# Attention scores on four 64-row by 64-column tiles of the matmul array in place of two 64-row by 128-column tiles

## The chip, the cores and the metric

The kernel runs on all 8 cores of one Trainium2 chip. Each core takes one of the 8 batch entries and shares nothing with the others. The metric is device microseconds of the slowest core.

## What is computed

Per batch entry, x is 2048 tokens by 1024 features. In short form:

```python
xn = layernorm(x)
q, k, v = xn @ Wq.T, xn @ Wk.T, xn @ Wv.T        # 16 heads of 64
attn = softmax((q @ k.T) / 8 * pmask)            # pmask: 1 inside a block of 8 places, else sigmoid(ipw)
s = attn @ v
h = relu(xn @ quantize(W1).T + b1)               # 4096 wide, ternary weights
g = silu(h @ quantize(W2).T + b2)
out = x + s * g
```

quantize() divides a weight matrix by the mean of its absolute values and rounds to -1, 0 or 1.

## The kernel before, in words

Everything on a core is written by hand for five instruction streams with semaphores between them. All tensors in SBUF are slices of one byte array, so the trace names every SBUF operand "arena" and every PSUM operand "PS"; the line number tells the steps apart. PSUM is eight banks of 128 partitions by 512 fp32 words.

**Three stages.** In the first, 16 blocks of 128 tokens are loaded, normalised, transposed by TensorE (`transposes`, L404) and multiplied with half of Wv (`v_first`, L413). The second is the attention with the feed-forward part woven in. The third, `TAIL`, is the rest of the feed-forward part, the product with the attention and the output.

**The attention loop.** `for g in range(NGR)` at the end of `tensor_program` runs 256 iterations. One iteration treats two blocks of 128 keys (`kc`) for one pair of heads (`hp`) and one block of 512 queries. On TensorE it issues, in this order:

1. `scores(g)` (matmuls on L456): for each of the two key blocks one matmul for each of the two heads. The stationary operand is 64 features by 128 keys of `kb`, the moving operand 64 features by 512 queries of `qb`. Head 0 lies on partitions 0 to 63, head 1 on 64 to 127, so the two matmuls sit on the upper and the lower half of the rows of the array. Each fills one PSUM bank of 128 keys by 512 queries. Key block 2j uses banks 0 and 1, key block 2j+1 banks 2 and 3. The second matmul of a key block adds one to `p_s`.
2. `pv(g - 1)` (L472): attention times values for the previous iteration, for each of two key blocks four matmuls of 128 rows by 32 columns, side by side in the array (a group of four that fills its columns).
3. sometimes `den(n)` (L490): row sums of the exponentials, one group of four such 128 x 32 matmuls.
4. `unit(SLOT[g])`: one piece of other work that the list `SLOT` puts there: a Q, K or V projection (L342, L371) or a piece of the feed-forward part (`F1`, `F2`, L342). Each is 32 matmuls of 128 x 32, that is eight groups of four, in bank 6 or 7. 252 of the 256 slots hold such a unit, two hold a tiny fp32 matmul for the quantisation threshold (L377), and two are empty.

So within an iteration every matmul but those of the scores has the tile shape 128 x 32. In the first and the third stage units use whole 128 x 128 tiles (L338, and L394 for the identity).

**Around the scores.** ScalarE (`exps`, L560) waits on `p_s` and turns the two banks of a key block into 1024 bf16 columns; `scores` waits on `a_exp` before it writes to the same banks again (L449), and `pv` waits on it too (L469). VectorE copies units out of PSUM (L645 to L679), adds exponentials (L713, L718) and quantises weights (L697, L702).

Before every matmul TensorE loads its stationary operand (a LDWEIGHTS instruction, shown as engine PEld on the same line).

Of the kernel before, what the change touches and what calls it, by code (L numbers as in the profile page):

```python
# [123 lines left out]
def build_nc():  # L124
# [17 lines left out]
    def at(off, cols, dtype):  # L142
        return arena[0:128, off:off + cols * (2 if dtype == BF16 else 4)].bitcast(dtype)
# [12 lines left out]
    kb = [at(o + 2 * T * i, T, BF16) for i in range(2)]  # L156
# [66 lines left out]
    def bank(i):  # L223
        return PS[:, 512 * i:512 * (i + 1)]
# [46 lines left out]
    def wait_out_of_psum(e, units):  # L271

        on_v = [EV_AT[u] for u in units if u not in ON_ACT]
        on_a = [EV_AT[u] for u in units if u in ON_ACT]
        if on_v:
            e.wait_ge(v_u, max(on_v))
        if on_a:
            e.wait_ge(a_u, max(on_a))
# [54 lines left out]
    def tensor_program(e):  # L333
# [97 lines left out]
        def scores(g):  # L431
            itp, j = g // 8, g % 8
            hp, qs = itp // TS, itp % TS
            if g == 0:
                e.wait_ge(a_xn, KC)
                e.wait_ge(a_v, KC)
            if j == 0:
                wait_out_of_psum(e, [("Q", itp)])
            if j % 2 == 0 and qs == 0:
                wait_out_of_psum(e, [("K", hp, j // 2)])  # L440
            q0, q1 = 256, 768
            step = None
            if j // 2 == qs:
                q0, step = (0, 512) if j % 2 == 0 else (256, 512)
            for kc in (2 * j, 2 * j + 1):
                gi = itp * KC + kc
                b = 2 * (kc % 2)
                if gi >= 2:
                    e.wait_ge(a_exp, gi - 1)  # L449
                for hh in range(2):  # L450
                    rows = slice(64 * hh, 64 * hh + 64)
                    if step is None:
                        rhs = qb[itp % 2][rows, q0:q1]
                    else:
                        rhs = qb[itp % 2].rearrange("p (b s c) -> p b s c", b=2, s=2)[rows, :, q0 // 256, :]
                    mm = e.matmul(bank(b + hh), kb[hp % 2][rows, kc * 128:(kc + 1) * 128], rhs,  # L456
                                  start=True, stop=True, tile_position=(64 * hh, 0))
                mm.then_inc(p_s, 1)

        def pv(g):  # L460
# [35 lines left out]
        for g in range(NGR):  # L496
            scores(g)
            if g >= 1:
                pv(g - 1)
            for n in DEN_AT.get(g, []):  # L500
                den(n)
            if SLOT[g] is not None:
                unit(SLOT[g])
# [356 lines left out]
```

## Time and profile before

| | before |
|---|---|
| median of 3 runs | 970.25 us (969.49 to 970.75) |
| profiled execution, its own time | 968.92 us |
| span of the profiled execution, slowest core | 967.3 us (cores: 965.1 to 967.3) |
| granted TensorE clock, mean of a core | 0.998 to 1.000 |
| TensorE matmul busy (PE) | 930.9 us, 96% |
| VectorE busy (DVE) | 758.8 us, 78% |
| ScalarE busy (ACT) | 627.5 us, 65% |
| matmuls, weight loads | 12524 each |

How to read it: the profiled execution is one run, its span goes from the first to the last instruction of the slowest core, and its own time is 1.6 us longer. Busy time is the union of a group's intervals, so matmuls that run side by side in the array are counted once. The interval of one matmul is far longer than its share of the array's time, since it holds the way through the array; how often one starts is what limits the engine. Clock 1.000 is the upper of its two levels, 2.4 GHz.

### The profile page before, as it was taken

To read this page: it belongs to the slowest core of one execution; us is meant where nothing else is said; L and a number is where in the kernel's file an instruction comes from. 1 tells how busy PE (TensorE), PEld (TensorE's weight loads), DVE (VectorE), ACT (ScalarE), POOL (GpSimd) and SP (SyncE) were. 2 spreads that over 40 slices of the span, in tenths; PEclk is the share of its full clock that TensorE was granted. 3 is DMA by queue.
4 is the path that set the end of the run, shared out by engine and by line. 5 is a ranking of instruction groups with operands and counts; after the bars stand their busy time and mean duration, and the time that the engine had idled before them with its cause. 6 is when DMAs were issued, how large, how long until landed. Compare 5 with 4: busy or idle time off the path is not lost.

```text
span 967.3 us, 32593 instructions; the slowest of 8 cores (965.1 to 967.3 us)
## 1 busy us (share of the span) xinstructions
PE 930.9 (96%) x12524; PEld 380.1 (39%) x12524; DVE 758.8 (78%) x1095; ACT 627.5 (65%) x739; POOL 27.4 (3%) x54
## 2 busy tenths in 40 slices
PE   2899999999999999999999999999999999999997
PEld 1443333333333333333333333333333333444443
DVE  3858879997788888888888888888788888732568
ACT  2566776777777777777777777777777775033322
POOL 0000000000000000000000000000000000100500
PEclk9999999999999999999999999999999999999999
DMA  8588696663110111121112110201110111631785
GB/s 211 145 228 258 238 297 207 228 222 113 35 45 26 44 47 46 45 46 45 28 43 46 46 46 25 62 30 46 35 46 25 45 46 46 170 114 66 207 286 183
DMA packets 30710, 100.71 MB, mean 104 GB/s; under 512 B 3680, under 2 KB 3680, under 8 KB 30304
## 3 DMA queue, kind: packets, MB, share of 16 engines
q1 hardware_dynamic: 20800, 75.56, 24.7%
q0 software_dynamic: 5152, 14.68, 7.4%
q10 hardware_dynamic: 4608, 8.39, 2.4%
q8 instruction: 104, 1.70, 0.7%
q14 instruction: 46, 0.38, 0.2%
HBM read 96.52 MB, written 8.39 MB: 108 GB/s over the span
## 4 chain that ended last, share of the span: by engine, by line
PE 86%; DVE 5%; DMA 4%; issue 3%; ACT 1%; DVEq 0%; SPq 0%; ACTq 0%
PE PS L342 41%; PE PS L472 14%; PE PS L456 13%; PE PS L338 11%; PE PS L371 3%; PE PS L490 2%; DMA arena<-xP 2%; DMA outT<-arena 2%; PE PS L413 2%; DVE arena L747 1%; ACT arena L560 1%; PE PS L404 1%; DVE arena L718 1%; DVE arena L683 0%; DVE arena L707 0%
## 5 line engine op out<-in xcount | busy, mean ns | idle before, releaser
L560 ACT ACTIVATE arena<-PS 128x1024 bf16<-128x1024 f32 x512 | 496.0, 1021 | 195.5 <-PE PS L456 195.5
L342 PE MATMUL PS<-arena 128*32 128x512 bf16 x7552 | 448.6, 379 | 1.1 <-DVE arena L667 1.1
L342 PEld LDWEIGHTS PS<-arena 128*32 128x32 bf16 x7552 | 203.2, 97 | 204.1 <-issue 1.8
L456 PE MATMUL PS<-arena 64*128 64x512 bf16 x1024 | 155.7, 381 | 2.8 <-ACT arena L560 2.6
L472 PE MATMUL PS<-arena 128*32 128x512 bf16 x2048 | 157.6, 384 | 0.3 <-DVE arena L707 0.3
L338 PE MATMUL PS<-arena 128*128 128x512 bf16 x672 | 151.2, 379 | 0.0
L713 DVE TENSOR_TENSOR arena<-arena 128x1024 bf16<-128x1024 bf16 x200 | 136.3, 681 | 0.4 <-ACT arena L560 0.4
L702 DVE SCALAR_TENSOR_TENSOR arena<-arena 128x1024 bf16<-128x1024 f32 x64 | 82.2, 1284 | 34.4 <-PE PS L338 24.8
L338 PEld LDWEIGHTS PS<-arena 128*128 128x128 bf16 x672 | 65.6, 98 | 79.3 <-issue 0.7
L667 DVE TENSOR_SCALAR arena<-PS,arena 128x512 bf16<-128x512 f32 x96 | 71.5, 746 | 17.6 <-PE PS L342 16.8
L718 DVE TENSOR_TENSOR arena<-arena 128x1024 bf16<-128x1024 bf16 x100 | 69.0, 690 | 7.8
L472 PEld LDWEIGHTS PS<-arena 128*32 128x32 bf16 x2048 | 31.6, 94 | 107.7 <-issue 107.3
L456 PEld LDWEIGHTS PS<-arena 64*128 64x128 bf16 x1024 | 29.9, 94 | 112.0 <-issue 111.6
L683 DVE TENSOR_REDUCE arena<-arena 128x1 f32<-128x2048 f32 x32 | 72.8, 2275 | 0.0
L596 ACT ACTIVATE arena<-PS,arena 128x512 bf16<-128x512 f32 x32 | 22.0, 687 | 51.9 <-PE PS L338 51.9
L679 DVE TENSOR_TENSOR arena<-arena,PS 128x512 bf16<-128x512 bf16 x64 | 43.6, 683 | 14.9 <-PE PS L342 10.1
L652 DVE TENSOR_SCALAR arena<-PS,arena 128x512 bf16<-128x512 f32 x32 | 24.0, 749 | 36.7 <-PE PS L342 36.1
L697 DVE TENSOR_SCALAR arena<-arena 128x1024 bf16<-128x1024 f32 x64 | 47.9, 748 | 0.8
L490 PE MATMUL PS<-arena 128*32 128x512 bf16 x424 | 41.4, 380 | 5.1 <-DVE arena L718 4.5
L605 ACT ACTIVATE arena<-PS 128x512 bf16<-128x512 f32 x32 | 19.1, 597 | 40.7 <-DVE arena L747 23.2
L571 ACT ACTIVATE arena<-arena 32x512 bf16<-32x512 f32 x64 | 39.7, 621 | 1.0
L413 PE MATMUL PS<-arena 128*128 128x512 bf16 x128 | 32.0, 396 | 4.7 <-DMA arena<-wvb 4.7
(51 smaller groups left out, 447.3 us busy)
## 6 DMA issues: line engine op xcount, KB each, us to landing
arena<-w1b SPq DMA_DIRECT2D x16, 1024.0 KB, 7.2
arena<-w1b SPq DMA_DIRECT2D x32, 512.0 KB, 3.7
arena<-w2b SPq DMA_DIRECT2D x16, 1024.0 KB, 7.4
arena<-w2b SPq DMA_DIRECT2D x32, 512.0 KB, 3.5
arena<-xP SPq DMA_DIRECT2D x16, 512.0 KB, 4.9
arena<-xT POOLq DMA_DIRECT2D x32, 256.0 KB, 10.0
outT<-arena ACTq DMA_DIRECT2D x32, 256.0 KB, 4.1
arena<-wvb POOLq DMA_DIRECT2D x2, 1024.0 KB, 14.8
```

The lines of the kernel that those rows point to most:

```text
L338: mm = e.matmul(out, stationary[:, c * 128:(c + 1) * 128], moving[c], start=(first and c == 0), stop=(c == 7))
L342: mm = e.matmul(out[32 * q:32 * q + 32, :], stationary[:, c * 128 + 32 * q:c * 128 + 32 * q + 32], moving[c], start=(first and c == 0), st ...
L413: mm = e.matmul(bank(2 + tc % 2), xn[:, c * T + tc * 128:c * T + (tc + 1) * 128], wv[0][:, c * 512:(c + 1) * 512], start=(c == 0), stop=(c ...
L456: mm = e.matmul(bank(b + hh), kb[hp % 2][rows, kc * 128:(kc + 1) * 128], rhs, start=True, stop=True, tile_position=(64 * hh, 0))
L472: mm = e.matmul(bank(4)[32 * q:32 * q + 32, :], vt[:, col:col + 32], pt[gi % PR][:, 512 * (q // 2):512 * (q // 2) + 512], start=(kc == 0), ...
L490: mm = e.matmul(bank(5)[32 * q:32 * q + 32, :], ones32[:], two[q // 2][:, 512 * (q % 2):512 * (q % 2) + 512], start=first, stop=last, tile ...
L560: e.activation(out=pt[gi % PR][:], in_=PS[:, b:b + 1024], func=AF.Exp, scale=0.125, bias=-4.0).then_inc(a_exp, 1)
L667: e.tensor_scalar(out=h[:, fc * T + ts * 512:fc * T + (ts + 1) * 512], in0=src, scalar1=b1r[:, qi * FCQ + fc:qi * FCQ + fc + 1], scalar2=0 ...
L683: e.tensor_reduce(out=gred[:, i:i + 1], in_=gam[i % GR][:], axis=AX.X, op=ALU.add, apply_absolute_value=True).then_inc(v_gam, 1)
L702: e.scalar_tensor_tensor(out=wz[n % QR][:], in0=stg[n % SR][:], scalar=thr[k][:, 0:1], in1=lt[:], op0=ALU.is_gt, op1=ALU.subtract).then_in ...
L713: e.tensor_tensor(out=tt[g % TR][:], in0=pt[(2 * g) % PR][:], in1=pt[(2 * g + 1) % PR][:], op=ALU.add).then_inc(v_t, 1)
L718: e.tensor_tensor(out=tt[g % TR][:], in0=tt[g % TR][:], in1=tt[(g + 1) % TR][:], op=ALU.add).then_inc(v_f, 1)
```

## The change

The change touches only the inner statement of `scores`. The 128 keys of a key block are split into two halves `c` of 64. Each half has a matmul of its own, with 64 features by 64 keys as the stationary operand and the same moving operand, on the column half `64 * c` of the array; it writes the partitions from `64 * c` of the same bank. A key block then takes four matmuls and four weight loads on four 64 x 64 tiles, where it took two of each on two 64 x 128 tiles. `p_s` is still raised once, by the last of them. Over the kernel there are 2048 score matmuls in place of 1024.

```diff
@@ -453,8 +453,10 @@
                         rhs = qb[itp % 2][rows, q0:q1]
                     else:
                         rhs = qb[itp % 2].rearrange("p (b s c) -> p b s c", b=2, s=2)[rows, :, q0 // 256, :]
-                    mm = e.matmul(bank(b + hh), kb[hp % 2][rows, kc * 128:(kc + 1) * 128], rhs,
-                                  start=True, stop=True, tile_position=(64 * hh, 0))
+                    for c in range(2):
+                        col = kc * 128 + 64 * c
+                        mm = e.matmul(bank(b + hh)[64 * c:64 * c + 64, :], kb[hp % 2][rows, col:col + 64], rhs,
+                                      start=True, stop=True, tile_position=(64 * hh, 64 * c))
                 mm.then_inc(p_s, 1)
```

## Rows read from the trace of the kernel before

**Rows 1.** The page: busy time by engine, and the chain that ended last.
```profile
PE 930.9 (96%) x12524; PEld 380.1 (39%) x12524; DVE 758.8 (78%) x1095; ACT 627.5 (65%) x739; POOL 27.4 (3%) x54
...
PE 86%; DVE 5%; DMA 4%; issue 3%; ACT 1%; DVEq 0%; SPq 0%; ACTq 0%
```

**Rows 2.** Busy time by stretch (us; engines, clock granted, DMA share, GB/s).
```profile
240.00:500.00 260.00, 257.46 (x4030) 101.06 (x4033) 218.26 (x336) 193.54 (x214) 2.64 (x5) 1.00 0.15 40
500.00:813.00 313.00, 310.91 (x4880) 122.25 (x4876) 263.75 (x409) 234.81 (x260) 2.64 (x5) 1.00 0.15 42
```

**Rows 3.** Chain in order of time, 500 to 506 us (start, us, what).
```profile
501.50 0.54 PE PS L456 x4
502.04 0.55 PE PS L472 x8
502.58 1.73 PE PS L342 x32
504.31 0.54 PE PS L456 x4
```

**Rows 4.** Groups by line (xcount | busy us, mean ns of one | idle before it).
```profile
L342 PE MATMUL PS<-arena 128*32 128x512 bf16 x7552 | 448.6, 379 | 1.1 <-DVE arena L667 1.1
L456 PE MATMUL PS<-arena 64*128 64x512 bf16 x1024 | 155.7, 381 | 2.8 <-ACT arena L560 2.6
L472 PE MATMUL PS<-arena 128*32 128x512 bf16 x2048 | 157.6, 384 | 0.3 <-DVE arena L707 0.3
```

**Rows 5.** Timeline of matmuls, narrow windows from 500.9 to 502.8 us (start, us, what).
```profile
500.89 0.61 PE L342 MATMUL PS<-arena 128*32 128x512 bf16 x8
...
501.11 0.39 PE L342 MATMUL PS<-arena 128*32 128x512 bf16 x4
...
501.43 0.39 PE L456 MATMUL PS<-arena 64*128 64x512 bf16 x2
501.66 0.38 PE L456 MATMUL PS<-arena 64*128 64x512 bf16 x2
...
501.96 0.40 PE L472 MATMUL PS<-arena 128*32 128x512 bf16 x4
...
502.19 0.39 PE L472 MATMUL PS<-arena 128*32 128x512 bf16 x4
502.41 0.39 PE L342 MATMUL PS<-arena 128*32 128x512 bf16 x4
```

**Rows 6.** The same view where 128 x 128 tiles meet the scores, 69 us.
```profile
69.29 0.38 PE L338 MATMUL PS<-arena 128*128 128x512 bf16 x1
69.60 0.39 PE L456 MATMUL PS<-arena 64*128 64x512 bf16 x2
```

**Rows 7.** The same view where 128 x 32 tiles meet 128 x 128, 816 us.
```profile
816.51 0.39 PE L472 MATMUL PS<-arena 128*32 128x512 bf16 x4
816.83 0.39 PE L338 MATMUL PS<-arena 128*128 128x512 bf16 x1
```

**Rows 8.** Weight loads of the fp32 threshold matmul, 139.7 to 139.9 us, one and two.
```profile
139.76 0.19 PEld L377 LDWEIGHTS PS<-arena 128*128 128x128 f32 x1 [0.42 <-issue]
139.76 0.30 PEld L377 LDWEIGHTS PS<-arena 128*128 128x128 f32 x2 [0.42 <-issue]
```

**Rows 9.** Weight loads of the transposes (128 x 128 bf16), one more in each window.
```profile
28.23 0.15 PEld L404 LDWEIGHTS PS<-arena 128*128 128x128 bf16 x2
...
28.23 0.21 PEld L404 LDWEIGHTS PS<-arena 128*128 128x128 bf16 x3
```

**Rows 10.** Groups of weight loads by line, columns as in the groups above.
```profile
L472 PEld LDWEIGHTS PS<-arena 128*32 128x32 bf16 x2048 | 31.6, 94 | 107.7 <-issue 107.3
L456 PEld LDWEIGHTS PS<-arena 64*128 64x128 bf16 x1024 | 29.9, 94 | 112.0 <-issue 111.6
```

**Rows 11.** What TensorE and ScalarE waited for (total us, times, longest us).
```profile
PE PS L490 <- DVE arena L718: 4.5, 7, 0.8
PE PS L456 <- ACT arena L560: 2.6, 5, 0.7
PE PS L342 <- DVE arena L667: 1.1, 1, 1.1
...
ACT arena L560 <- PE PS L456: 195.5, 251, 2.3
```

## The prediction

> **What bounds the kernel now.** I read the page first. TensorE is busy for 930.9 of 967.3 us and holds 86% of the chain that ended last [rows 1]. The busy time by stretch says the same of the attention loop alone: 568.4 of 573 us, at the upper clock level, with VectorE at 482 and ScalarE at 428 [rows 2]. So what an iteration costs is what TensorE takes for it, and a nanosecond more or less in each of the 256 iterations is 0.26 us of the time.
>
> The chain in order of time shows one iteration: 0.54 us of scores, 0.55 of attention times values, 1.73 of a unit, then the next scores 2.81 us after the first [rows 3]. 1.73 us is eight groups of four at 0.216, and the timeline shows that step between group starts where nothing changes: 500.89 to 501.11, 502.19 to 502.41, to the view's 10 ns [rows 5]. Two score pairs at 0.216 would take 0.43. The rest is at the two changes of tile shape. From the last unit group to the first score pair it is 0.32 us, not 0.22; from the second pair to the first group of L472 it is 0.30; and the first step behind each change is 0.23 (501.43 to 501.66, 501.96 to 502.19) [rows 5]. Together some 0.22 us of an iteration, or 56 us of the kernel, go to changing shape. The question is what four 64 x 64 tiles do to these steps.
>
> **The change, part by part.**
>
> *Array time of the scores.* A pair that fills both row halves steps in 0.22 to 0.23 us; so does a group of four that fills four column strips [rows 5]. The four new tiles fill the same cells and stream the same 512 columns. I take 0.216 a key block as now: nothing gained or lost. Both bounds: four tiles side by side as L472 has them (no cost), or the two column halves of a row half taking turns, 2 x 256 x 0.216 = 111 us more. I take the first, since the strips share their rows in the same way and still run together.
>
> *The changes of shape.* I compare changes of different kinds. 64 x 128 to 128 x 32 alters both sides: 0.30 [rows 5]. 128 x 128 to 64 x 128 alters only the rows: 0.31 [rows 6]. 128 x 32 to 128 x 128 alters only the columns: 0.32 [rows 7]. So each costs 0.09 to 0.10 above the step, whichever side alters and from small to large or back. 64 x 64 still differs from 128 x 32 on both sides, so both changes of an iteration remain, at 0.31 and 0.30. The page titled "TensorEngine Tiling (Array Packing)" of the Trainium skill says under Key Properties that changing the tiling mode drains TensorE; that rules for none of the two shapes.
>
> *What two more matmuls a key block add.* The matmuls of a group do not start together. Here the groups by line give a fine measure, since L456 and L472 both do two steps right behind a change: 155.7 us over 256 iterations is 608.2 ns for two pairs, 157.6 over 256 is 615.6 ns for two fours [rows 4]. The 7.4 ns are the later start of the last of four. Whoever comes next waits for that last one: 128 x 32 to 128 x 128 (four, then one) reads 0.32 from first to first [rows 7], 64 x 128 to 128 x 32 (two, then four) 0.30 [rows 5], 128 x 128 (one) 0.31 [rows 6]. Within the stream of fours this lateness costs nothing, because the next group is late as well; at a change it is paid. The change into the scores starts from a unit's four now as then; only the change out of them starts from the new four. So 256 x 7.4 ns = 1.9 us. Bounds: the mean durations in the two groups differ by 3 ns (381, 384) [rows 4], so the true lateness is between 4.4 and 7.4 ns, 1.1 to 1.9 us; I take 7.4, which also fits the step from 0.39 to 0.40 for one pair and one four [rows 5].
>
> *The 1024 more weight loads.* Two of the four in each iteration's key blocks are new. Those of the second key block lie beside the first one's 0.23 us, as they do for L472, whose eight loads an iteration fit in the same place: the idle time before both groups of loads is alike, 112.0 and 107.7 us [rows 10]. That cover is gone only for the first key block, right behind the change, where the load starts with its matmul. What is exposed of it today is inside the 0.01 us by which the first step behind a change is longer, and it is the same for 32 and for 128 columns [rows 5]. Its price for 64 columns is not in this trace. From below: less than now by at most that 0.01 us, 2.6 us in all. From above: the fp32 load, the slowest one there is, gives way to the next after 0.30 - 0.19 = 0.11 us for 128 columns, 0.86 ns a column [rows 8], so 64 columns at that rate are 55 ns, and at most 14 us in all if none of it were hidden. I take zero, since the row nearest to it, four narrow loads of L472 behind a change, has the same 0.23 as two wide ones of L456.
>
> *Instructions and semaphores.* Per iteration 8 more in TensorE's stream; L472 and the units issue eight in each 0.216 us [rows 3], so the scores' sixteen in 0.43 keep the pace. `p_s` is raised once as before, 7 ns later; behind it on ScalarE is the exp of that key block, which waits for TensorE in 251 places anyway [rows 11]. ScalarE is busy for 428 of 573 us [rows 2], so it does not become late. No DMA of the kernel is moved.
>
> *Where it is hidden.* In some 13 of the 256 iterations TensorE waits for VectorE or ScalarE [rows 11], and there 7 ns vanish: 0.1 us. Sum: 1.9 - 0.1 = 1.8 us. The profiled execution goes from 968.9 to 970.7; its time lies 1.3 below the median of 970.25, which goes to 972.1. A measurement of this kernel can tell about 0.2%, 1.9 us, from no change, so the forecast lies at that edge: slower by 0.19%.
>
> **The rivals.**
>
> *Slow loads (slower, clearly).* A 64-column load takes longer than what the change of shape covers. Reckoned at the fp32 load's 0.86 ns a column [rows 8], 32 columns take 27 ns and 64 take 55. If the strips' 27 ns is what is just covered now, 27 ns more are exposed at each change into the scores: 256 x 27 = 7.0 us, on top of 1.8: 979.1. For it: 128 x 128 bf16 loads follow each other after 0.21 - 0.15 = 0.06 us [rows 9], half of the fp32 figure, so there is a faster way to load 128 columns, and 64 need not have it. Against it: the strips and the wide tiles show the same 0.23. It decides once a 64-column load outlasts the cover by over 1 ns. Beside it stands a rule: the same tiling page says, under Restrictions, that column tiling turns off Fast Weight Load, and "TensorE: Matmul & The Clock Gate" ties that mode to 128 columns. By it the wide score tiles have the fast load today and lose it; a 64-column load at that page's P / 1.2 is 53 ns, an estimate, and the time is this rival's. The trace agrees that bf16 128-column loads are faster than fp32 ones; no row shows a 64-column one. Chance 0.25.
>
> *Cheaper change (faster).* The finer tiles let their loads run ahead, so that part of the change into the scores vanishes. At the same 27 ns an iteration: 1.8 - 7.0, that is 965.1; all of the 0.10 us would give 946. For it: the load before the scores starts only together with them. Against it: the finest tiles in the trace, 128 x 32, gain nothing, neither going in nor coming out [rows 5, 7]. It decides from 15 ns an iteration. Chance 0.10.
>
> *No concurrency (much slower).* The halves take turns: 1083. Against it the four strips. Chance 0.03.
>
> *Nothing at all.* The lateness is absorbed, because the last of four ends with the others in truth and only its record starts later: 970.3. Chance 0.12.
>
> **How the numbers follow.** The forecast's case has 0.50: its 1.1 to 1.9 us and the scatter of a median straddle the edge, so it gives 0.27 to within 0.2% and 0.23 to slower. Nothing at all adds 0.12 to within. Slow loads and turns add 0.28 to slower. Cheaper change gives 0.09 to faster and 0.01 to within. In sum: faster 0.09, within 0.2% 0.40, slower 0.51. The range leaves out the cheaper change, the turns, and what lies beyond slow loads: 969.3 (nothing at all, with scatter) to 980.0 (slow loads with 0.9 of scatter).
>
> **What the profile after would show.** Right: L456 has 2048 matmuls, about 157.6 us busy like L472, and each has 512 columns; the chain of waits has scores at 0.54 to 0.55 and an iteration at 2.82; the steps in and out read 0.32 and 0.31; the clock stays at 1.00. Slow loads would show as a first step within the scores of 0.25 or more in place of 0.23. A cheaper change would show as a step in below 0.30. Turns would show as L456 busy for over 250 us. The prediction is wrong if an iteration's length moves by more than 0.01 us, in either direction, or if time goes to another line than L456.

## The result, and the profile after

The changed kernel takes 975.61 us (median of 3 runs, 975.37 to 976.04) against 970.25 before: ratio 1.0057, 95% interval 1.0034 to 1.0080. It is 5.4 us slower. The forecast was 972.1 with a range of 969.3 to 980.0, and slower with a chance of 0.51. The profiled execution has a span of 974.4 us (cores: 969.7 to 974.4) at the same clock, 0.998 to 1.000. In some executions of any of these kernels the cores of one die run at a lower clock and take longer; every time given below is without them.

The page of the changed kernel, in the order of its groups by line (L458 is what L456 was, L474 what L472 was, L492 what L490 was):

```profile
PE 934.2 (96%) x13529; PEld 386.4 (40%) x13548; DVE 759.3 (78%) x1095; ACT 627.6 (64%) x739; POOL 27.5 (3%) x54
...
L342 PE MATMUL PS<-arena 128*32 128x512 bf16 x7552 | 448.7, 379 | 1.0 <-DVE arena L669 1.0
...
L458 PE MATMUL PS<-arena 64*64 64x512 bf16 x2048 | 161.0, 388 | 2.7 <-ACT arena L562 2.5
L474 PE MATMUL PS<-arena 128*32 128x512 bf16 x2048 | 157.8, 384 | 1.1 <-issue 1.1
```

Against [rows 4] the units (448.7) and the values (157.8) are where they were. The scores are busy for 161.0 us, not 155.7, and not the 157.6 that the prediction named either: 628.9 ns an iteration, 20.7 more than before where 7.4 were forecast. The groups of weight loads (columns as in [rows 10]) show the new ones to be longer, 104 ns each where loads of 128 and of 32 columns have 94:

```profile
L458 PEld LDWEIGHTS PS<-arena 64*64 64x64 bf16 x2048 | 37.7, 104 | 111.9 <-issue 111.8
L474 PEld LDWEIGHTS PS<-arena 128*32 128x32 bf16 x2048 | 31.4, 94 | 104.3 <-issue 104.1
```

The chain of the changed kernel in order of time, 500 to 506 us:

```profile
500.69 0.56 PE PS L458 x8
501.24 0.55 PE PS L474 x8
...
502.00 1.73 PE PS L342 x32
503.73 0.56 PE PS L458 x8
```

The piece of the scores is 0.56 us in place of 0.54 [rows 3]. The rest is unchanged. (The iteration from 500.69 also has a row-sum group of 0.21 us, left out above; without it the iteration is 2.83 us, where it was 2.81.) The timeline of its matmuls in narrow windows from 503.3 to 504.7 us shows where inside the scores it sits:

```profile
503.34 0.39 PE L342 MATMUL PS<-arena 128*32 128x512 bf16 x4
503.66 0.41 PE L458 MATMUL PS<-arena 64*64 64x512 bf16 x4
...
503.90 0.39 PE L458 MATMUL PS<-arena 64*64 64x512 bf16 x4
504.21 0.40 PE L474 MATMUL PS<-arena 128*32 128x512 bf16 x4
...
504.44 0.39 PE L474 MATMUL PS<-arena 128*32 128x512 bf16 x4
504.66 0.39 PE L342 MATMUL PS<-arena 128*32 128x512 bf16 x4
```

Read against [rows 5]: the way in, from the first matmul of the unit's last group to the first of the scores, is 0.32 us as before (503.34 to 503.66), and the way out, from the last group of the scores to the first of the values, 0.31 where it was 0.30 (503.90 to 504.21), which is the later last matmul. The first step within the scores is 0.24 us (503.66 to 503.90) where it was 0.23. The prediction had named 0.25 or more as the sign of slow loads, so this lies between its case and that one. The step behind the other change, within L474, is still 0.23. The unrounded starts in the same trace give the medians over 255 iterations: 240 ns for the first step within the scores, where the kernel before has 226, and 226 within the values in both. The last matmul of a group of the scores starts 10 ns behind the first, where it was 3. From there to the values it is 306 ns in both kernels, and from the unit's last matmul to the scores it is 309 ns, where it was 312. Added up, 14 + 7 - 3, an iteration is 18 ns longer.

The waits of TensorE in the changed kernel (slowest core; total us, times, longest us) have something else that the rows of before have not:

```profile
...
PE PS L492 <- DVE arena L720: 4.2, 7, 0.8
PE PS L458 <- ACT arena L562: 2.5, 5, 0.7
PE PS L492 <- issue: 2.0, 1, 2.0
PE PS L474 <- issue: 1.1, 2, 0.9
PE PS L342 <- DVE arena L669: 1.0, 1, 1.0
...
PE PS L338 <- issue: 0.2, 1, 0.2
```

The waits for VectorE and ScalarE are those of [rows 11]. Three lines with "issue" are new: in 3.3 us TensorE waited for nothing that the profile shows. In seven of the eight cores such waits in the attention loop come to 0.8 to 3.1 us, in the eighth there are none. In the profiled execution of before no core has more than 0.5. These waits change from one execution to the next: in a second profiled execution of the same changed kernel (the run `f1_after_again` below) they come to at most 1.8 us in the loop, and in two cores to nothing.

The loop by itself, from the first matmul of the scores to the last, scatters far less than the whole time. Before, it takes 744.1 to 744.3 us in seven cores and 745.1 in the eighth, the one with the 0.5 us wait. In the changed kernel it takes 748.0 us in the two cores of the second execution that have no such wait, and up to 751.7 us in the cores of the first that have most of it.

### The profile page after: what moved, and what is told of

It is laid out like the page before. It is cut to its first block, busy times and chain, and to the rows that moved or that the text cites. A ratio compares the mean times of both kernels' runs of the same rounds, so it can differ in the third digit from the quotient of the medians.

```text
span 974.4 us, 34622 instructions; the slowest of 8 cores (969.7 to 974.4 us)
## 1 busy us (share of the span) xinstructions
PE 934.2 (96%) x13529; PEld 386.4 (40%) x13548; DVE 759.3 (78%) x1095; ACT 627.6 (64%) x739; POOL 27.5 (3%) x54
## 4 chain that ended last, share of the span: by engine, by line
PE 90%; DVE 4%; DMA 2%; issue 2%; ACT 1%; DVEq 0%; SPq 0%; ACTq 0%
PE PS L342 40%; PE PS L338 15%; PE PS L458 14%; PE PS L474 13%; PE PS L371 3%; PE PS L492 2%; DMA arena<-xP 2%; PE PS L413 2%; ACT arena L562 1%; PE PS L394 1%; PE PS L404 1%; DVE arena L720 1%; DVE arena L685 0%; DVE arena L709 0%; DVE arena L715 0%
## 5 line engine op out<-in xcount | busy, mean ns | idle before, releaser
L342 PE MATMUL PS<-arena 128*32 128x512 bf16 x7552 | 448.7, 379 | 1.0 <-DVE arena L669 1.0
L458 PE MATMUL PS<-arena 64*64 64x512 bf16 x2048 | 161.0, 388 | 2.7 <-ACT arena L562 2.5
L474 PE MATMUL PS<-arena 128*32 128x512 bf16 x2048 | 157.8, 384 | 1.1 <-issue 1.1
L338 PE MATMUL PS<-arena 128*128 128x512 bf16 x659 | 150.2, 379 | 0.8 <-issue 0.2
L458 PEld LDWEIGHTS PS<-arena 64*64 64x64 bf16 x2048 | 37.7, 104 | 111.9 <-issue 111.8
L474 PEld LDWEIGHTS PS<-arena 128*32 128x32 bf16 x2048 | 31.4, 94 | 104.3 <-issue 104.1
L492 PE MATMUL PS<-arena 128*32 128x512 bf16 x424 | 41.9, 380 | 6.6 <-DVE arena L720 4.2
L749 DVE TENSOR_TENSOR arena<-arena 128x512 f32<-128x512 bf16 x32 | 21.9, 688 | 20.4 <-ACT arena L607 20.4
```

Of the source, the lines that this page charges most:

```text
L338: mm = e.matmul(out, stationary[:, c * 128:(c + 1) * 128], moving[c], start=(first and c == 0), stop=(c == 7))
L342: mm = e.matmul(out[32 * q:32 * q + 32, :], stationary[:, c * 128 + 32 * q:c * 128 + 32 * q + 32], moving[c], start=(first and c == 0), st ...
L458: mm = e.matmul(bank(b + hh)[64 * c:64 * c + 64, :], kb[hp % 2][rows, col:col + 64], rhs, start=True, stop=True, tile_position=(64 * hh, 6 ...
L474: mm = e.matmul(bank(4)[32 * q:32 * q + 32, :], vt[:, col:col + 32], pt[gi % PR][:, 512 * (q // 2):512 * (q // 2) + 512], start=(kc == 0), ...
L492: mm = e.matmul(bank(5)[32 * q:32 * q + 32, :], ones32[:], two[q // 2][:, 512 * (q % 2):512 * (q % 2) + 512], start=first, stop=last, tile ...
```

## The experiments

Two things were to be explained: 14 ns at the first step in each iteration, and the idle time put down to issue. My **load theory** for the first: only the first weight load behind a change of shape is exposed, and one of 64 columns is longer than one of 32, or one of 128. The rivals: what costs is the order of the four, the number of loads, or the tiling of both rows and columns. My **supply theory** for the second: TensorE's own instructions come late while the DMA engines are nearly full.

**The order of the four.**

```diff
-                for hh in range(2):
+                for c, hh in ((0, 0), (0, 1), (1, 0), (1, 1)):
...
-                    for c in range(2):
-                        col = kc * 128 + 64 * c
+                    col = kc * 128 + 64 * c
...
```

> The kernel after with the order of its four score matmuls changed: column half 0 of both row halves, then column half 1 of both. Load theory (what the changed kernel pays beyond the later last matmul is the longer load of 64 columns right behind the change of shape): the order is nothing, the scores are busy for 629 ns an iteration as in the kernel after (161.0 us in all), the first step within them stays 0.24 us, time within 1 us of the kernel after. Neighbour theory (two column halves of the same row half, issued one behind the other, hinder each other's loads): the first step falls back to 0.23, busy to about 615 ns an iteration (157.5 us), time 3 to 4 us below the kernel after.

Measured: 975.12 us against 970.45 before on the same chip, one run of each. The group of the scores:

```profile
L457 PE MATMUL PS<-arena 64*64 64x512 bf16 x2048 | 161.0, 388 | 2.7 <-ACT arena L561 2.5
```

161.0 again. Which half is issued behind which makes no difference.

**Eight tiles with 32-column loads.**

```diff
-                    for c in range(2):
-                        col = kc * 128 + 64 * c
-                        mm = e.matmul(bank(b + hh)[64 * c:64 * c + 64, :], kb[hp % 2][rows, col:col + 64], rhs,
-                                      start=True, stop=True, tile_position=(64 * hh, 64 * c))
+                    for c in range(4):
+                        col = kc * 128 + 32 * c
+                        mm = e.matmul(bank(b + hh)[32 * c:32 * c + 32, :], kb[hp % 2][rows, col:col + 32], rhs,
+                                      start=True, stop=True, tile_position=(64 * hh, 32 * c))
```

> Scores on eight tiles of 64 rows by 32 columns a key block. Load theory: a 32-column load is covered as it is for attention times values, so the first step within the scores is 0.23 us, as in the kernel before. The last of eight starts 7 x 3.5 = 24 ns behind the first, so busy is 226 + 24 + 379 = 629 ns an iteration (161 us), and the way out of the scores begins 21 ns later than in the kernel before: about 5.4 us slower than before, near the time of the kernel after by another sum. Tile theory (tiling rows and columns at once, or the number of loads behind a change, is what costs): the first step is longer than the 0.24 of the four tiles, 0.25 or more, busy above 645 ns an iteration (165 us), and the time at least 9 us above before.

The timeline of its matmuls, narrow windows around 504.5 us:

```profile
504.31 0.41 PE L458 MATMUL PS<-arena 64*32 64x512 bf16 x8
...
504.54 0.40 PE L458 MATMUL PS<-arena 64*32 64x512 bf16 x8
504.87 0.40 PE L474 MATMUL PS<-arena 128*32 128x512 bf16 x4
```

The first step is back at 0.23, with rows and columns tiled and eight loads behind the change. The way out is 0.33 (504.54 to 504.87), where four tiles had 0.31 and two 0.30: the later last matmul, as the load theory counts it. The group is busy for 161.2 us; 161 was expected. So far the load theory holds and its rivals don't. But the time was 985.06 us in its one run, 14.6 above the 970.45 beside it, where 5.4 were expected. Its waits show why:

```profile
...
PE PS L371 <- issue: 3.4, 3, 1.8
PE PS L342 <- issue: 2.9, 2, 2.0
PE PS L458 <- ACT arena L562: 2.7, 5, 0.7
PE PS L492 <- issue: 1.5, 1, 1.5
```

These are 7.8 us of issue in the slowest core, 8.0 with one more of 0.2, and the sums of the eight cores go from 2.3 to 8.0. This kernel has 15596 matmuls, 3072 more than before. It is the supply question, enlarged. Four of its cores lost a little more behind such stops or several short waits in a row, since the granted clock was 0.50 (the lower level, 1.2 GHz) in a stretch there. In the slowest core the matmuls had stopped for 2.04 us before 214.53 us, and its row from 215.2 us (columns as in [rows 2]) reads:

```profile
215.20:218.60 3.40, 3.40 (x41) 0.94 (x40) 0.75 (x1) 1.94 (x2) 0.00 (x0) 0.50 0.94 326
```

**Two tiles with 64-column loads, elsewhere.** The scores are those of the kernel before; the values get wider tiles.

```diff
-                for q in range(4):
-                    col = 128 * (hp * KC + kc) + 32 * q
-                    mm = e.matmul(bank(4)[32 * q:32 * q + 32, :], vt[:, col:col + 32],
-                                  pt[gi % PR][:, 512 * (q // 2):512 * (q // 2) + 512],
-                                  start=(kc == 0), stop=(kc == KC - 1), tile_position=(0, 32 * q))
+                for q in range(2):
+                    col = 128 * (hp * KC + kc) + 64 * q
+                    mm = e.matmul(bank(4)[64 * q:64 * q + 64, :], vt[:, col:col + 64],
+                                  pt[gi % PR][:, 512 * q:512 * q + 512],
+                                  start=(kc == 0), stop=(kc == KC - 1), tile_position=(0, 64 * q))
```

> The scores as before (two tiles of 64 x 128), but attention times values on two tiles of 128 rows by 64 columns in place of four of 128 x 32. This puts one more change of shape in each iteration, between values and what follows, so the time rises by about 0.1 x 256 = 25 us, to some 995; what is to be read is the first step within the values, right behind the change. Load theory: 0.24 us, since 64 columns are loaded, though there are only two loads and no row tiling; busy 240 + 3 + 379 = 622 ns an iteration (159.4 us). Tile theory (rows and columns tiled at once, or many loads): 0.23 us and 608 ns (155.8 us).

Measured: 997.1 us, 26.7 above the 970.45 beside it, the price of one more change of shape in each iteration. The timeline around 504.4 us, and the group of the values:

```profile
503.84 0.38 PE L456 MATMUL PS<-arena 64*128 64x512 bf16 x2
504.15 0.41 PE L472 MATMUL PS<-arena 128*64 128x512 bf16 x2
...
504.39 0.38 PE L472 MATMUL PS<-arena 128*64 128x512 bf16 x2
504.70 0.40 PE L342 MATMUL PS<-arena 128*32 128x512 bf16 x4
```
```profile
L472 PE MATMUL PS<-arena 128*64 128x512 bf16 x1024 | 159.3, 391 | 0.0
```

The step within the values is 0.24 now (504.15 to 504.39), and they are busy for 159.3 us; the load theory said 159.4 and its rival 155.8. Two loads of 64 columns over all rows hold up the first step as much as four on half the rows do. The way out, 0.31, is again that of any change.

**96 columns on the wide tiles.**

```diff
-                    mm = e.matmul(bank(b + hh), kb[hp % 2][rows, kc * 128:(kc + 1) * 128], rhs,
+                    wide = 96 if g >= 2 else 128
+                    mm = e.matmul(bank(b + hh)[0:wide, :], kb[hp % 2][rows, kc * 128:kc * 128 + wide], rhs,
                                   start=True, stop=True, tile_position=(64 * hh, 0))
```

> The kernel before with only 96 of the 128 keys of each block in the stationary operand, on the same two tiles of 64 x 128, from the third iteration on. Left out: the scores of 32 keys in each block, whose PSUM rows keep older values. Load theory, with 14 ns for each 32 columns beyond the first 32: the first step within the scores is 226 + 28 = 254 ns, busy 636 ns an iteration (163 us in place of 155.7), time 7 us above before. Tile theory, or if the speed of the load hangs on the tile and not on the number of columns: 0.23 us, 608 ns, time as before within 1 us.

```profile
504.85 0.42 PE L457 MATMUL PS<-arena 64*96 64x512 bf16 x2
...
505.10 0.38 PE L457 MATMUL PS<-arena 64*96 64x512 bf16 x2
505.41 0.40 PE L473 MATMUL PS<-arena 128*32 128x512 bf16 x4
```

The step is 0.25 us (504.85 to 505.10; 253 ns as the median), and the group is busy for 162.7 us, 163 expected. Less work in the array, and yet slower. A load of 96 columns is longer than one of 128: 117 ns as the mean of its group of weight loads, against 94. That the full 128 columns load in a faster way, on the wide tiles too, is the reading that fits. The length of the others goes with their columns: first steps of 226, 240 and 253 ns for 32, 64 and 96, or 13 to 14 ns for each 32 columns, 0.43 ns a column.

The time was 974.37 against 970.45, 3.9 us more in one run of each where 7 were expected. The loop says more: it takes 749.3 to 749.9 us in all eight cores, 5.2 in the middle above before. The first step is 27 ns longer and the way in 3 shorter, so 24 ns in 254 iterations give 6.1 us, and TensorE's waits for VectorE and ScalarE in the slowest core fell from 9.1 to 7.8 us. What is left of the difference lies outside the loop, where single runs scatter.

**With and without a change before it.** The kernel after with the matmuls of each key block issued twice in a row, and the kernel before likewise:

```diff
-                for hh in range(2):
+                for again in range(2):
+                    for hh in range(2):
...
```

(The rest is the same lines, further in.)

> The changed kernel with the four score matmuls of each key block issued twice in a row, so that two of the four groups of four in a visit to this shape no longer stand behind a change. The output is the same. Load theory (the longer load shows only where nothing covers it, right behind the change): steps of 0.24, 0.22, 0.22 us between the four groups, busy 240 + 2 x 216 + 10 + 379 = 1061 ns an iteration (271.6 us); the time rises by 256 x 0.432 = 111 us over the kernel after, to some 1086. Rival (every group of 64 x 64 tiles pays for its loads): steps of 0.24, 0.23, 0.23, busy about 1089 ns (278.8 us) and 1093 us.

> The kernel before with each pair of score matmuls issued twice in a row, the partner of the kernel with the doubled fours; the output is the same. Both theories: steps of 0.23, 0.22, 0.22 us, busy 226 + 432 + 3 + 379 = 1040 ns an iteration (266.2 us), 111 us above before, 1081. By the load theory the doubled fours stay 4 to 6 us above this one, as the single fours above the single pairs; by its rival 10 us or more.

The groups of four in the first, a window for each pair of neighbours:

```profile
505.42 0.63 PE L459 MATMUL PS<-arena 64*64 64x512 bf16 x8
505.66 0.60 PE L459 MATMUL PS<-arena 64*64 64x512 bf16 x8
505.88 0.60 PE L459 MATMUL PS<-arena 64*64 64x512 bf16 x8
```

The starts step by 0.24 and then 0.22; the pair right behind the change is 0.63 long, the others 0.60. In the second they step by 0.23 (503.06 to 503.29) and 0.21 (to 503.50). The medians over the loop are 240, 216 and 216 ns, and 226, 216 and 216. Busy: 272.4 and 266.2 us, against 271.6 and 266.2 expected for exposed first loads, and 278.8 for loads that are paid each time. The times are 1078.83 and 1071.59 us in one run each, 7 and 9 us below what was expected: TensorE's waits for VectorE and ScalarE in the loop, 9.1 us before, are 2.0 and 2.1 us here, which I had not reckoned with. Their distance, 7.2 us, is above the 4 to 6 of the load theory and below the 10 of its rival. The loop decides it: in the cores without an issue wait it takes 850.1 to 850.4 us in the first and 845.3 to 845.5 in the second, 5 us apart, as the load theory has it. The rest is in the slowest core of the first. It has one issue wait of 2.2 us, and behind it the granted clock was 0.50 in a stretch in which the groups of four stepped in 427 ns and not in 216:

```profile
224.50:227.50 3.00, 3.00 (x29) 0.85 (x28) 0.75 (x1) 1.35 (x2) 0.00 (x0) 0.50 0.94 280
```

No core of the second has an issue wait over 0.6.

**Half of the iterations.**

```diff
-                    for c in range(2):
+                    n = 1 + g % 2
+                    for c in range(n):
+                        w = 128 // n
...
```

The two lines behind it take `w` in place of 64. Beside this kernel the changed kernel itself ran again, without any edit.

> The changed kernel itself, again, beside the others of this chip. Expected by every theory: 5.4 us above before (ratio 1.0057), of which the steps of the scores give 256 x 18 ns = 4.6 us (7 ns the later last matmul, 14 ns the load of 64 columns, less 3 ns at the way in), and stalls of TensorE that the waits put down to issue, 0.8 to 2.9 us a core, the rest.

> Only every second iteration makes its scores on four 64 x 64 tiles, the others on two 64 x 128. Load theory: each iteration pays for itself, so the scores are busy for 158.3 us, midway between 155.7 and 161.0, and the steps bring 2.3 us. The stalls that the waits put down to issue should be smaller than in the kernel after, as 512 matmuls and 512 loads are added in place of 1024 and 1024: in all 2.3 to 3.0 us above before, 972.5 to 973.3. Rival (the price hangs on alternating between shapes or on a threshold, not on the count): nearly all of the 5.4 us or nearly none of it.

Measured on one chip: the changed kernel 1.0063 of before (1.0045 to 1.0081), the half of it 1.0037 (1.0024 to 1.0049), 6.1 and 3.6 us by these ratios. The medians themselves are 975.27 (three runs) and 972.88, against 969.82: 5.4 and 3.1 us. The group of the scores is busy for 158.4 us; 158.3 was the midpoint. So each iteration pays for itself. The time lies inside the expected 972.5 to 973.3, and by either measure it is nearer to a half than to all or nothing.

**Less traffic, for the supply.** The sums of absolute weights load 1 MB blocks in the first quarter of the span. These two kernels load and sum half of each:

```diff
-                src = (w1d if i < NGAM else w2d)[256 * (i % NGAM):256 * (i % NGAM + 1), :]
+                src = (w1d if i < NGAM else w2d)[256 * (i % NGAM):256 * (i % NGAM) + 128, :]
...
-                e.dma_start(out=gam[i % GR][:], in_=src.rearrange("(b p) n -> p b n", p=128)
-                            ).then_inc(d_gam[i % GR], 16)
+                e.dma_start(out=gam[i % GR][:, 0:1024], in_=src).then_inc(d_gam[i % GR], 16)
```

> The kernel before, but the sums of absolute weights that set the quantisation thresholds read only half of each block: 16 MB less is loaded in the first quarter of the span. Left out: half of the weights in these two sums, so the thresholds are about halved. It is the partner of the next kernel. The time falls by a few us, since VectorE's sums in the loop take half as long and TensorE waits for it less (10 us of waits in the loop now).

> The changed kernel with the same half of the sums left out as in its partner. Supply theory (TensorE's own instructions come late while the DMA engines are nearly full, and the changed kernel has 2048 more of them): with the load halved, the waits put down to issue (0.8 to 2.9 us a core in the kernel after) fall below 0.5 us, and the difference to the partner is what the steps give, 4.3 to 4.7 us. Rival (these stalls come with the tiles themselves): they stay at 1 to 2 us in most cores, and the difference is 5.4 us or more.

Measured: 966.83 us (0.9971 of before, 0.9961 to 0.9981) and 971.48 us (1.0016, 1.0006 to 1.0026). The difference is 4.6 us, in the expected 4.3 to 4.7. The waits of TensorE behind the first stage, in the slowest core of the second kernel, hold no issue any more:

```profile
...
PE PS L491 <- DVE arena L719: 4.2, 7, 0.8
PE PS L457 <- ACT arena L561: 2.5, 5, 0.7
PE PS L473 <- DVE arena L708: 0.2, 1, 0.2
```

No core has more than 0.2 us of issue in the loop. The loop takes 741.9 to 742.0 us in every core of the first kernel and 745.9 to 746.0 in every core of the second, so 3.9 us is what the steps cost: 256 x 18 ns = 4.6 us, less 0.8 us by which TensorE waits less for VectorE and ScalarE (7.7 and 6.9 us in the slowest cores). The other 0.7 us of the measured 4.6 lie outside the loop, within the scatter.

The busy time of that stretch, 84 to 240 us, for the kernels before, after and after with half the sums, in this order (PE, PEld, DVE, ACT, POOL, clock, DMA share, GB/s):

```profile
84.00:240.00 156.00, 152.13 (x2372) 60.10 (x2368) 133.10 (x141) 110.14 (x122) 1.58 (x3) 1.00 0.69 222
```
```profile
84.00:240.00 156.00, 149.51 (x2514) 60.56 (x2510) 131.56 (x139) 107.42 (x119) 1.59 (x3) 1.00 0.74 221
```
```profile
84.00:240.00 156.00, 153.27 (x2592) 61.33 (x2584) 105.93 (x144) 111.67 (x123) 1.58 (x3) 1.00 0.44 132
```

In the kernel after TensorE loses 2.6 us of busy time there against before. With the DMA share down from 0.74 to 0.44 it has it back. The kernel before, at a share of 0.69, lost nothing to speak of: it takes the load and the added instructions together. One such wait looks like this in the kernel after: the timeline of matmuls from 159.6 us, and the DMA queues of 159 to 163 us (packets, MB, share of 16 engines).

```profile
159.89 0.38 PE L492 MATMUL PS<-arena 128*32 128x512 bf16 x1
162.22 0.40 PE L492 MATMUL PS<-arena 128*32 128x512 bf16 x3 [1.95 <-issue]
```
```profile
q1 hardware_dynamic: 301, 1.15, 93.6%
q8 instruction: 1, 0.02, 2.0%
```

The engine stops between the first and the second matmul of a group of four, where the program has no wait. In these 4 us 301 packets of weights pass and one packet of instructions, and the weights hold 93.6% of the engines.

The trace's own packet records tie the stop to that packet. Queue q8 carries TensorE's instructions: by the pages it has 96 packets of 16 KB with 11500 matmuls, 104 with 12524, 112 in the changed kernel and 128 with 15596, one packet for each 256 matmuls and loads added. All eight cores come to the group of four shown above at 158 to 161 us:

| core | packet landed, us | matmuls go on, us | between, us |
|---|---|---|---|
| 0 | 159.65 | 160.89 | 1.24 |
| 1 | 159.80 | 161.28 | 1.48 |
| 2 | 160.06 | 161.41 | 1.35 |
| 3 | 158.28 | 159.59 | 1.32 |
| 4 | 160.80 | 162.22 | 1.42 |
| 5 | 160.39 | 161.94 | 1.54 |
| 7 | 158.55 | 159.84 | 1.28 |
| 6 | 156.72 | 160.81, no stop | 4.09 |

In three profiled executions of the four tiles (the changed kernel twice, and once in the other order) the loop has 40 stops (over 0.26 us from one matmul to the next of the same line) within the values, the row sums or a unit. In all 40 the matmuls go on 1.0 to 1.5 us after a packet of q8 has landed. Where the packet had landed 1.7 us or more ahead of this group, there is no stop, in the full kernel as in the one with half the sums.

**Eight tiles with less traffic.** The edit of the eight tiles, with the same half left out:

> Scores on eight tiles of 64 x 32 a key block, with half of the data of the threshold sums left out, the third of the kernels with that cut. With all data the eight tiles ran 14.6 us above before in one run, and 1.5 to 7.7 us a core were waits put down to issue. Supply theory: those waits fall below 1 us here, and what is left is what the steps give: 20 ns later out of the scores less 2 ns at the way in, 256 x 18 = 4.6 us above the half-sum partner with two wide tiles (966.9), so 971.5, the same as the four tiles there. Rival (eight tiles are slow in themselves): 975 us or more.

Measured: 973.25 us, 1.0039 of before (1.0025 to 1.0053). That is 6.4 us above the partner, which ran on another chip (before had 969.88 us there and 969.82 here), where 14.6 had been lost with all the data. The issue waits fall to between 0.2 and 1.4 us a core, not below 1 in all of them, and the time lies between the 971.5 of the supply theory and the 975 of its rival. Most of what the eight tiles lost beyond their steps was supply; some 1.8 us above 4.6 are left, of which the issue waits that remain are at most 1.4. The loop takes 746.3 to 747.8 us, 4.3 to 5.8 above the partner's.

## Why the prediction was right, and where not

The direction and the range held, and the mechanism of the forecast is there; it is a third of the whole. That the kernel came out slower by clearly more than 0.2% was not the forecast's own case, whose 1.8 us lay at that edge; what carried it beyond was the mechanism of the rival of slow loads, which had a chance of 0.25, and the stops, which had none. So the call of slower, at 0.51, owes something to luck. By its own sign the prediction failed: an iteration's length was not to move by more than 0.01 us, and it moved by 0.018, and some time went to other lines than L456, as stops. By its own steps:

- **Array time of the scores: right.** Four 64 x 64 tiles step in 0.22 us where nothing changes before them, as two wide ones do.
- **Changes of shape: right.** Both remain, 0.32 in and 0.31 out. The way out counts from the last matmul of the group, 306 ns with two, four or eight tiles alike: 0.30, 0.31, 0.33 us from first to first.
- **The later last matmul, 7.4 ns: right.** The busy time rose by 20.7 ns, of which 14 are the first step and some 7 are this. 1.9 us.
- **The weight loads, taken at zero: this step failed.** The row nearest to it was taken to be L472, with loads of 32 columns, and those of 128 columns showed the same 0.23; I took this to mean that the width does not matter. The reading that fits the runs is that the two are equal for different reasons: 32 columns are few, and 128 load in a faster way. What lies between them is longer than both: 240 ns for 64, 253 for 96. It cost 14 ns an iteration, 3.6 us, inside the bounds given (-2.6 to 14). The rival of slow loads had the mechanism and twice the size: it went by the fp32 load's 0.86 ns a column [rows 8], where bf16 takes 0.43. The rule of the Trainium skill, "TensorEngine Tiling (Array Packing)", Restrictions, that column tiling turns off Fast Weight Load, agrees with the 64-column runs. The 96 columns lay on a tile of full width and were slow too, so the count of 128 columns decides, as the Trainium skill's "TensorE: Matmul & The Clock Gate" has it under Weight-path perf modes. The same page's figure for the length of a load, columns / 1.2 in ns (section LDWEIGHTS), is not borne out here: by it 32 more columns are 27 ns, an estimate, and the runs show 13 to 14.
- **Instructions "keep the pace": wrong in part.** They do while they arrive. The 2048 more matmuls and loads are issued in time, but in the stretch where the DMA engines are at 0.74 TensorE ran dry. The prediction had counted instructions against TensorE's rate alone, and written that no DMA of the kernel is moved; eight more packets of instructions are. The price: the half-sum pair is 4.6 us apart, and with all the data it is 5.4 to 6.1 us in two comparisons, so about 1 us, with intervals of some 2 us on each. The loop says 3.9 us without stops and 5.9 in the middle core of the profiled execution, 5.0 in that of the second one, so 1 to 2 us; in its slowest cores it was 3.6 to 3.7.
- **Hidden in waits, 0.1 us: too small.** The prediction let 7 ns vanish in each of 13 waits. But the waits for VectorE and ScalarE fell from 7.7 to 6.9 us in the half-sum pair, 0.8 us. That TensorE comes to each such wait later by all that it has lost since the one before is the reading that fits.

The sum, in the prediction's form: 256 x (7 + 14 - 3) ns = 4.6 us from the steps, of which 3 ns are the shorter way in; less 0.8 us hidden in waits, so 3.8, and the loops without a stop are 3.8 and 3.9 us longer. With 1 to 2 us of supply on top it is 4.8 to 5.8, against 5.4 measured. Why the way in is 3 ns shorter (309 for 312 ns from the unit's last matmul) is open.

No version that beats the kernel before came out of this. Two tiles of 64 x 128 have the fewest instructions, the fast load and the earliest last matmul at once. The eight tiles, the wide values and the 96 columns each give up one of these and pay for it.

## What to carry to other kernels

Where tiles of different shape alternate, count from the last matmul issued in a group, and price the first weight load behind each change by its columns: 32 and the full 128 were cheap here, 64 and 96 were not. More and smaller matmuls for the same work also need more instructions fetched; if that falls into a stretch with full DMA queues, look for waits put down to issue between two matmuls of one group, and compare where they end with where the packets of the instruction queue land. Where such stops differ from core to core and the slowest core sets the time, compare the loop in the cores that have none. Two rows that show the same duration for a small and a large operand don't bound the one in between, unless both take the same path.

## What was not expected of the hardware

- A load of 96 columns of bf16 held up the first step of the wide tiles longer than a load of 128: 253 against 226 ns.
- TensorE stood still for 2.0 us (core 4) and 2.5 us (core 5) in one piece inside a group of matmuls, while the DMA engines were 96% and 99% busy. The waits went with the load (up to 3.1 us a core at a DMA share of 0.74 in that stretch, 0.2 at 0.44) and with the number of instructions (up to 8.0 us a core with 15596 matmuls). In all 40 stops of three executions the matmuls went on 1.0 to 1.5 us after a 16 KB packet of TensorE's instructions had landed.
- Each change of tile shape costs about 0.1 us: one more in each of 256 iterations took 26.7 us, with the 14 ns of its 64-column load in it.
